# Inverse transform folded to 124 lags in plain fp32, with the even and odd parts joined on VectorE

## The edit

The table of the inverse transform has an even half (cosines) and an odd half (sines) about the centre, so a position and its mirror differ only in the sign of the odd part. The inverse now computes the even and the odd part for 124 lags each, into two halves of a bank, with one plain fp32 table (high and low parts of the table added up on GpSimd once) and the unsplit spectrum. `y_high` on ScalarE and `low_y` on GpSimd go. New are `odd_copy`, which brings the odd part of both sequences to SBUF on ScalarE, and `unfold`, two additions of 248 elements on VectorE for each 128 channels. The products get a fourth buffer, and their sums are written straight to what TensorE reads. The order is moved too: `forward(1)` stands before five of the six `u_chunk`, the third `low_w2` and all later splits of GpSimd wait for `lo2` (the end of the normalisation of tile 0), `product_sum(3, 1)` and all of sequence 3's inverse lie inside the expert loop.

```diff
         raw.close()
-        inv_hl = sb("inv_hl", [HALF, MF, 2 * LO], F32R)
-        yc, ys = sb("yc", [HALF, 2, CH]), sb("ys", [HALF, 2, CH])
-        PR = 3
+        y_f = [sb(f"y_f{s}", [HALF, MF, CH]) for s in range(2)]
+        inv_sb = sb("inv_sb", [HALF, MF, 2, HALF])
+        PR = 4
         pr = [sb(f"pr{r}", [HALF, 2, CH]) for r in range(PR)]
-        y_hi = [sb("y_hi0", [HALF, MF, CH], F32R)]
-        y_lo = [sb("y_lo0", [HALF, MF, CH], F32R)]
+        odd_sb = [sb(f"odd_sb{c}", [P, NB, HALF]) for c in range(MC)]
+        att_sb = [sb(f"att_sb{r}", [P, NB, 2, HALF]) for r in range(2)]
...
-        y_hi.append(sb("y_hi1", [HALF, MF, CH], F32R))
-        y_lo.append(sb("y_lo1", [HALF, MF, CH], F32R))
+        sb("apart", [HALF, 2 * MF, CH])
         y_sb = sb("y_sb", [P, MC, TOK])
...
                     sp.dma_start(lag_table[:], lag_dft).then_inc(lag_dft_in, 16)
+                    sp.dma_start(inv_sb[:], inv_parts.rearrange("k m (p l) -> k m p l", p=2)[:, :, :, 0:HALF]
+                                 ).then_inc(inv_in, 16)
             sp.dma_start(wo_sb[:], wo).then_inc(wo_in, 16)
...
             pool.tensor_tensor(uv_lo[:], uv_sb[:], uv_hi[:].bitcast(F32), ALU.subtract).then_inc(uv_lo_done, 1)
+            pool.wait_ge(inv_in, 16)
+            pool.tensor_tensor(inv_sb[:, :, 0], inv_sb[:, :, 0], inv_sb[:, :, 1], ALU.add).then_inc(inv_sum, 1)
...
-            def low_y(b, k):
-
-                if b >= 2 and k == 0:
-                    pool.wait_ge(inv_mm, MC * (b - 2) + MC)
-                pool.wait_ge(yhi_done, 2 * b + k + 1)
-                pool.tensor_tensor(y_lo[b % 2][:, 2 * k:2 * k + 2], (yc, ys)[k][:],
-                                   y_hi[b % 2][:, 2 * k:2 * k + 2].bitcast(F32), ALU.subtract).then_inc(ylo_done, 1)
-
-
             pool.wait_ge(rows_in, 16)
             pool.wait_ge(spec_done, 1)
             pool.tensor_tensor(spec[0:1, 0], spec[0:1, 0], row_sb[:, R_BR:R_BR + CH], ALU.add).then_inc(spec_bias, 1)
-            pool.wait_ge(g_mm, 2)
-            pool.dma_start(inv_hl[:], inv_parts).then_inc(inv_in, 16)
             low_w1(0)
             low_eo(1)
             low_w1(1)
-            low_y(0, 0)
-            low_y(0, 1)
             low_eo(2)
-            low_y(1, 0)
-            low_y(1, 1)
+            low_w1(2)
+            low_w2(0)
             low_eo(3)
-            low_w1(2)
+            low_w2(1)
             low_w1(3)
-            low_w2(0)
-            low_y(2, 0)
-            low_y(2, 1)
-            low_y(3, 0)
+
+            pool.wait_ge(lo2, 1)
+            low_w2(2)
             low_w1(4)
-            low_w2(1)
-            low_y(3, 1)
-            low_w2(2)
+            low_w2(3)
             low_w1(5)
-            low_w2(3)
             low_w1(6)
...
                     if c == 0:
-                        pe.wait_ge(inv_in, 16)
+                        pe.wait_ge(inv_sum, 1)
                     pe.wait_ge(u_act, 5 + c if 4 + c < T * MC else c + 1)
                 if c == 0:
-                    pe.wait_ge(ylo_done, 2 * b + k + 1)
+                    pe.wait_ge((yc_done, ys_done)[k], b + 1)
                 if t > 0 and half == 0 and k == 0:
-                    pe.wait_ge(y_done, MC * (t - 1) + c + 1)
-                o = bank[4 + c][:, LO * half:LO * half + LO]
+                    pe.wait_ge(unfolded, 2 * MC * (t - 1) + 2 * c + 2)
+                at = LO * k + HALF * half
+                o = bank[4 + c][:, at:at + HALF]
                 for m in (2 * k, 2 * k + 1):
-                    hi, lo = (inv_hl[:, m, LO * p:LO * p + LO] for p in range(2))
-                    yh, yl = y_hi[b % 2][:, m, P * c:P * c + P], y_lo[b % 2][:, m, P * c:P * c + P]
-                    pe.matmul(o, yh, hi, start=m == 0, stop=False, skip_group_check=True)
-                    pe.matmul(o, yh, lo, start=False, stop=False, skip_group_check=True)
-                    mm = pe.matmul(o, yl, hi, start=False, stop=m == MF - 1, skip_group_check=True)
+                    mm = pe.matmul(o, y_f[b % 2][:, m, P * c:P * c + P], inv_sb[:, m, 0], start=m == 2 * k,
+                                   stop=m == 2 * k + 1, skip_group_check=True)
                 if k == 1:
...
                 v_chunk(k)
-            for k in range(T * MC):
+            u_chunk(0)
+            forward(1)
+            for k in range(1, T * MC):
                 u_chunk(k)
...
-            forward(1)
             inverse_all(0)
...
             inverse(2, 1, MC - 1)
-            for c in range(MC):
-                inverse(3, 0, c)
...
                             prep_gate(0)
-                        if 3 <= k < 3 + MC:
-                            inverse(3, 1, k - 3)
-                        if k == 14:
+                        if 4 <= k < 4 + 2 * MC:
+                            inverse(3, (k - 4) // MC, (k - 4) % MC)
+                        if k == 17:
                             prep_att(1)
...
-            def y_high(b, k):
-                if b >= 2:
-                    act.wait_ge(inv_mm, MC * (b - 2) + MC)
-                act.wait_ge((yc_done, ys_done)[k], b + 1)
-                act.activation(y_hi[b % 2][:, 2 * k:2 * k + 2], (yc, ys)[k][:], ACT.Copy).then_inc(yhi_done, 1)
+            def odd_copy(t, c):
+
+                act.wait_ge(inv_mm, MC * (NB * t + NB - 1) + c + 1)
+                if t > 0:
+                    act.wait_ge(unfolded, 2 * MC * (t - 1) + 2 * c + 2)
+                act.activation(odd_sb[c][:].rearrange("p b l -> p (b l)"), bank[4 + c][:, LO:2 * LO], ACT.Copy
+                               ).then_inc(odd_out, 1)
...
             u_silu(2)
-            y_high(0, 0)
+            eo_high(2)
             u_silu(3)
             u_silu(4)
             u_silu(5)
-            y_high(0, 1)
-            eo_high(2)
             act.preload_act_table_set("natural_log_exp_and_others")
-            y_high(1, 0)
             w1_high(2)
             w2_high(0)
-            y_high(1, 1)
+            w1_high(3)
             eo_high(3)
-            w1_high(3)
+            w2_high(1)
+            for c in range(MC):
+                odd_copy(0, c)
             w1_high(4)
-            w2_high(1)
-            y_high(2, 0)
             w2_high(2)
-            y_high(2, 1)
+            prep_sq(0)
             w2_high(3)
-            prep_sq(0)
             prep_rstd(0)
-            y_high(3, 0)
             w1_high(5)
             prep_hi(0)
-            y_high(3, 1)
...
                             w1_high(3 + k)
+                        if 10 <= k < 10 + MC:
+                            odd_copy(1, k - 10)
                         if k == 20:
...
-                if b >= 1:
-                    dve.wait_ge(ylo_done, 2 * b - 1 + k)
+                if b >= 2:
+                    dve.wait_ge(inv_mm, MC * (b - 2) + MC)
                 dve.wait_ge(even_used, 2 * b + k + 1)
                 dve.wait_ge(odd_used, 2 * b + k + 1)
                 p = 4 * b + 2 * k
-                dve.tensor_tensor((yc, ys)[k][:], pr[p % PR][:], pr[(p + 1) % PR][:], (ALU.subtract, ALU.add)[k]
+                dve.tensor_tensor(y_f[b % 2][:, 2 * k:2 * k + 2], pr[p % PR][:], pr[(p + 1) % PR][:], (ALU.subtract, ALU.add)[k]
                                   ).then_inc((yc_done, ys_done)[k], 1)
...
+            def unfold(t, c):
+
+                n = MC * t + c
+                dve.wait_ge(odd_out, n + 1)
+                if n >= 2:
+                    dve.wait_ge(y_done, n - 1)
+                even = bank[4 + c][:, 0:LO].rearrange("p (b l) -> p b l", b=NB)
+                for h, op in enumerate((ALU.add, ALU.subtract)):
+                    dve.tensor_tensor(att_sb[n % 2][:, :, h], even, odd_sb[c][:], op).then_inc(unfolded, 1)
+
             def gated(t, c):
-                dve.wait_ge(inv_mm, MC * (NB * t + NB - 1) + c + 1)
+                n = MC * t + c
+                dve.wait_ge(unfolded, 2 * n + 2)
                 if t > 0:
                     dve.wait_ge(att_done, t)
-                dve.tensor_tensor(y_sb[:, c], bank[4 + c][:, 0:TOK], u[t][:, c], ALU.mult).then_inc(y_done, 1)
+                dve.tensor_tensor(y_sb[:, c], att_sb[n % 2][:].rearrange("p b h l -> p (b h l)"), u[t][:, c], ALU.mult
+                                  ).then_inc(y_done, 1)
...
             product_odd(2, 0)
-            for c in range(MC - 1):
-                gated(0, c)
+            product_odd(2, 1)
+            unfold(0, 0)
+            unfold(0, 1)
+            gated(0, 0)
+            unfold(0, 2)
+            gated(0, 1)
+            gated(0, 2)
             product_sum(2, 0)
-            gated(0, MC - 1)
-            product_odd(2, 1)
+            prep_h2(0)
             product_sum(2, 1)
-            prep_h2(0)
             product_even(3, 0)
             product_even(3, 1)
+            prep_rstd(0)
             product_odd(3, 0)
+            prep_xn(0)
+            product_odd(3, 1)
+            prep_lo(0)
             product_sum(3, 0)
-            prep_rstd(0)
-            product_odd(3, 1)
-            prep_xn(0)
```

(14 more changed lines are left out.)

## What the kernel has to compute

```python
h = conv(x)                                        # (32, 248, 128)
# gated unit, on the layer-normed h, d1 = 384
u, v = silu(x @ Wu.T + bu), silu(x @ Wv.T + bv)
a = rpe_net(idx)                                   # (2n, d1): one filter per channel
y = rfft(v, 2n) * rfft(a, 2n)
out = irfft(y, 2n)[:, :, :n]
h = h + (u * out) @ Wo.T + bo
# experts, on the layer-normed h
hidden = relu(x @ W1[e] + b1[e]); eout = hidden @ W2[e] + b2[e]
h = h + sum_e combine[:, e] * eout                 # combine: softmax gates, top 2 renormalised
```

## The kernel as it stood

| what | before |
|---|---|
| median of 3 runs | 182.54 us |
| lowest, highest | 181.48, 189.73 us |
| span of the profiled execution, core 7 (slowest) | 180.5 us |
| spans of the 8 cores | 176.5 to 180.5 us |
| TensorE matmul busy | 165.8 us (92%) |
| VectorE busy | 138.6 us (77%) |
| ScalarE busy | 119.1 us (66%) |
| GpSimd busy | 91.5 us (51%) |
| chain that ended last | PE 63%, DVE 20%, issue 6%, DMA 3%, ACT 3%, POOL 3% |

### One profiled run, no edit

The page is one execution under the profiler, slowest core; times in us unless marked ns, Lnnn a source line. Parts: engine busy times, 40 slices in busy tenths (PEclk is TensorE's granted clock), DMA queues, the critical chain, the costliest instruction groups (busy, mean ns, idle before and its releaser), DMA issues.

```text
span 180.5 us, 2538 instructions; the slowest of 8 cores (176.5 to 180.5 us)
## 1 busy us (share of the span) xinstructions
PE 165.8 (92%) x800; PEld 133.2 (74%) x800; DVE 138.6 (77%) x264; ACT 119.1 (66%) x214; POOL 91.5 (51%) x80
## 2 busy tenths in 40 slices
PE   7999599999987999794999999989999999999981
PEld 7336388899976578673888687858888888888871
DVE  4999946899999998688269384796898587667693
ACT  3655236988455364392588387859788888888850
POOL 8317500498849977993009717642322133332193
PEclk9999756999999999999799999999999999999999
DMA  4999930097000062000481000000000880000001
GB/s 64 289 279 234 204 110 7 0 211 241 4 0 0 0 140 98 0 0 4 112 299 45 0 0 0 2 0 0 4 0 4 171 337 0 4 2 0 0 0 56
DMA packets 3839, 13.17 MB, mean 73 GB/s; under 512 B 509, under 2 KB 1021, under 8 KB 3570
## 3 DMA queue, kind: packets, MB, share of 16 engines
q1 hardware_dynamic: 3538, 11.54, 23.3%
q0 software_dynamic: 288, 1.48, 3.6%
HBM read 12.47 MB, written 0.54 MB: 72 GB/s over the span
## 4 chain that ended last, share of the span: by engine, by line
PE 63%; DVE 20%; issue 6%; DMA 3%; ACT 3%; POOL 3%; SPq 1%; DVEq 0%; POOLq 0%; ACTq 0%
PE ps L760 7%; PE ps L756 7%; PE ps L803 7%; PE ps L757 7%; PE ps L776 7%; PE ps L777 7%; DMA row_sb<-rows 3%; DVE ys L1250 3%; DVE pr L1240 3%; DVE yc L1250 2%; DVE pr L1235 2%; PE ps L546 2%; DVE hid_lo L1426 2%; PE ps L535 2%; PE ps L639 1%
## 5 line engine op out<-in xcount | busy, mean ns | idle before, releaser
L1426 DVE TENSOR_TENSOR hid_lo<-hid,hid_hi 128x496 fp32r<-128x496 f32 x63 | 48.1, 766 | 25.8 <-ACT hid_hi L1029 23.3
L1023 ACT ACTIVATE hid<-ps,start_sb 128x496 f32<-128x496 f32 x64 | 43.3, 676 | 22.7 <-PE ps L760 17.3
L434 POOL TENSOR_TENSOR h<-h,scaled 128x496 f32<-128x496 f32 x15 | 25.5, 1703 | 56.8 <-DVE scaled L1384 56.8
L1029 ACT ACTIVATE hid_hi<-hid 128x496 fp32r<-128x496 f32 x63 | 38.5, 610 | 0.0
L756 PE MATMUL ps<-hl,w_hi 128*128 128x496 f32 x64 | 26.6, 416 | 0.0
L760 PE MATMUL ps<-hl,w_hi 128*128 128x496 f32 x64 | 25.2, 393 | 0.9 <-DVE hl L1291 0.9
L776 PE MATMUL ps<-hid_hi,w_hi 128*128 128x496 f32 (+1 forms) x68 | 25.8, 379 | 0.0
L777 PE MATMUL ps<-hid_hi,w_lo 128*128 128x496 f32 (+1 forms) x68 | 25.7, 378 | 0.0
L757 PE MATMUL ps<-hl,w_lo 128*128 128x496 f32 x64 | 24.9, 390 | 0.0
L803 PE MATMUL ps<-hid_lo,w_hi 128*128 128x496 f32 x60 | 23.7, 396 | 0.8 <-DVE hid_lo L1426 0.8
L625 PE MATMUL ps<-inv_hl,y_hi 124*128 124x248 f32 x48 | 14.3, 298 | 1.8 <-POOL y_lo L391 1.8
(11 more groups left out here) (204 smaller groups left out, 341.2 us busy)
## 6 DMA issues: line engine op xcount, KB each, us to landing
cb<-comb_dram SPq DMA_DIRECT2D x8, 496.0 KB, 8.0
w_raw<-w SPq DMA_DIRECT2D x4, 512.0 KB, 20.1
w_raw<-w SPq DMA_DIRECT2D x2, 1024.0 KB, 8.0
inv_hl<-inv_parts POOLq DMA_DIRECT2D x1, 961.0 KB, 7.4
xt<-x_t SPq DMA_DIRECT2D x2, 375.0 KB, 6.6
out_t<-h SPq DMA_DIRECT2D x2, 248.0 KB, 5.2
lag_table<-lag_dft SPq DMA_DIRECT2D x1, 480.5 KB
fwd_hl<-fwd_parts POOLq DMA_DIRECT2D x1, 480.5 KB, 11.6
```

The costliest lines, as they stand in the source:

```text
L434: pool.tensor_tensor(h2[t][:], h2[t][:], scaled[e % 2][:], ALU.add).then_inc(added, 1)
L1023: act.activation(hid[j % NH][:], bank[k % 2][:, 0:TOK], ACT.Relu, bias=col(C_B1 + k)).then_inc(hid_r, 1)
L1029: act.activation(hid_hi[j % NR][:], hid[j % NH][:], ACT.Copy).then_inc(hid_h, 1)
L1426: dve.tensor_tensor(hid_lo[k % NR][:], hid[j % NH][:], hid_hi[k % NR][:].bitcast(F32), ALU.subtract).then_inc(hid_l, 1)
```

## A guess before measuring

VectorE's path to the expert loop was taken as the bound. Savings of 6.9 us less 2.2 for unfolding open the loop 4.7 us sooner; less 1.2 inside it, 182.5 less 3.5 gives 179.0 us, range 175.2 to 182.6.

## Timing with the edit

New time over old: 1.079, so slower.

| what | before | after |
|---|---|---|
| median of all runs | 186.13 us (4 runs) | 195.94 us (4 runs) |
| lowest run | 181.48 us | 195.31 us |
| span of the profiled execution, slowest core | 180.5 us (core 7) | 193.9 us (core 5) |
| core 7 of the profiled execution | 180.5 us | 186.7 us |
| TensorE matmul / VectorE busy, slowest core | 165.8 / 138.6 us | 173.4 / 136.8 us |

The ratio is 1.079 (95% interval 1.063 to 1.094): slower, where 179.0 us was forecast. One thing is needed to read it: in each of the four executions of the new kernel one or two cores ended 5 to 9 us behind the median core, while the two executions of the kernel before that the ratio is taken from (182.54 and 181.48 us) ended too early for such a core. The median core is the cleaner measure. It went from 179.6 us (14 executions beside the experiments, 176.7 to 180.5) to 187.5 us (186.7 to 188.0), 7.9 us more.

What follows compares the result with a forecast made beforehand.

Steps and rivals of the forecast that it cites:

- most hide, and I charge 1.2 us: Inside the expert loop: the added addition, unfold operations, ScalarE copies and fp32 matmuls mostly hide, costing 1.2 us.
- The loop opens about 4.7 us sooner: Ahead of the expert loop: 6.9 us saved on VectorE's path, less 2.2 us for six unfold additions.
- The clock was read as full: Ahead of the expert loop: TensorE has gaps but its granted clock is full; no cost was set for it.
- The mechanism between GpSimd and VectorE: Ahead of the loop: GpSimd's low parts slow VectorE; removing eight gives 1.4 us at an addition, 1.0 at the subtraction.
- The cost of TensorE's own work: In the inverse: a 124-column plain fp32 product takes about 0.21 us, 48 take 10 us, against 17.3 us for split steps.
- The strongest rival: At the loop's opening: held-back splits crowd in, TensorE waits and loses clock; loop loses 8 us, 186 us; no separate chance.

## Looking back

### Why the prediction was wrong

The forecast was 179.0 us, faster by 3.5; the new kernel took 195.9 us. **The main cause of the loss is the expert loop.** From the first turn of the gates (their transpose on TensorE) to the last matmul it takes 98.8 us on core 7, before 92.7, while the turn itself comes no sooner (83.8 and 83.7 us). The loss lies where the work of tile 1 runs between the expert passes: from 95 to 115 us TensorE is busy 16.34 of 20 us at full clock, before 20.00 of 20. Two steps missed by about the same amount: the loop's price, 1.2 us forecast and 6.1 measured, and the gain ahead of it, 4.7 us forecast and none measured.

- **The step that failed: "most hide, and I charge 1.2 us" for the loop.** It was 6.1 us. The work was counted as mostly hidden, without its place in VectorE's order. VectorE owes TensorE one low part per pass of 1.36 us. Unfolding (0.72 us for each 128 channels), a gate and a scaling stand between two low parts, and the next comes 3.10 us after the last. By the trace of core 7, 3.6 of the 6.1 us are idle time of TensorE. Without the joining of tile 1 the idle time fell by 2.1 us and the stretch by 2.5 us; with the residual sum of tile 1 one pass sooner, by 1.4 and 1.8 us. About 1.5 us more are TensorE's own work: five parts of sequence 3's inverse of 0.44 us now stand behind the turn, where one of 0.69 us stood. The rest, under 1 us, is not explained.
- **The places count, and not only the work.** At full clock behind the turn the loop took 91.0 us before and 98.3 with the change (measured with TensorE's wait ahead of the projection filled, the loop unchanged). With the same side jobs three passes sooner it took 95.6 us, so 2.7 us belong to the late places. With the even half of the last inverse and the odd sum ahead of the loop again, and the rest of the old order, it took 93.2 us, another 2.4 us; these two kernels also differ ahead of the loop, so the size of that share is measured and its cause argued. The remaining 2.2 us go with the fold itself.
- **"The loop opens about 4.7 us sooner": it opened 0.2 us sooner** (74.47 against 74.68 us on core 7), and no sooner when counted from VectorE's first spectral product (37.9 us after it, before 37.8). The parts of this step came out differently. The low part that opens the loop did fall by 1.0 us, to 0.68, with GpSimd idle. But the last gate of tile 0 ended 24.1 us after the first product, before 23.6: the unfolding took the place of what was saved, and the sums of sequence 1 still took 2.05 and 1.86 us (0.99 with GpSimd idle), the first beside the low part of the forward transform's input, the second beside GpSimd's weight splits, moved up into the place of the dropped low parts. And all of VectorE's joining now stood ahead of the projection. TensorE waited 4.70 us, the granted clock fell from its level of 2.4 GHz to that of 1.2, and the projection took 5.15 us; six such records take 2.50 at full clock. With part of the wait filled by matmuls, the one core that kept its clock reached the turn 1.1 to 1.8 us ahead of the other seven. The gap is not the order's alone: with the fold in the old order TensorE was idle for 3.8 or 3.9 of the 5 us ahead of the projection, before the change for 1.3.
- **The clock was read as full and left at that.** The page showed it full ahead of the loop before the change, with TensorE's gaps short. The change made one gap long, and this the prediction did not ask. The Trainium skill, TensorE: Matmul & The Clock Gate, section "HAM oscillation — how this bites in real kernels", describes a kernel whose waits between bursts of matmuls, there for DMA, throttle the array again each time; this trace agrees, here for a wait on VectorE, with 0.63 in the stretch behind the gap.
- **The mechanism between GpSimd and VectorE was right, and bit elsewhere.** Products that read PSUM took 0.94 us in both kernels, whatever GpSimd did. The gate of the kernel before read PSUM and took 0.66 to 0.68 us; after the unfolding it reads SBUF twice, and took 1.08, 1.31 and 1.11 us beside GpSimd, 0.66 and 0.67 without it. The Trainium skill, SBUF — State Buffer, section "SBUF: two separate sides", says that a VectorE instruction with two SBUF inputs and a GpSimd instruction that reads SBUF take turns at a shared pair of ports; these rows agree.
- **The cost of TensorE's own work was right.** A plain fp32 product of 124 columns was estimated at 0.21 us; two of them take 0.44 us in the chain.
- **The strongest rival had the size and not the place.** It gave the loop a loss of 8 us, through weight splits crowding its opening. The loss is 6.1 us, but from the first matmul that reads the opening low part to the turn it took 9.3 us, before 9.0: the opening has 0.3 us of it.
- **The order, not the fold, is the larger part.** The fold with its buffers and unfolding in the old order of work took 186.1 us in an execution without a late core, 4 us above the kernel before (182.1 us). The new kernel's lowest is 195.3 us, but with two late cores; on the median core, which they leave out, it is 181.5 us with the old order, before 179.3, new 186.7. The fold was wrongly taken as a gain in itself: it saves TensorE matmuls that were not the limit, and adds VectorE work where VectorE is.

Of the 13.9 us between 182.0 us, the median of the two executions before without a late core (one that ends 5 to 9 us behind the median core), and 195.9 after, some 8 are on the median core (6.2 on core 7, whose stretches are explained above; on four other cores of the new kernel TensorE also stood still in tile 1 for 0.8 to 1.7 us, behind the load of the gates). The rest belongs to single late cores: in the profiled execution core 5 had the clock at 0.50 from 9 to 30 us and was 5.6 us late at the first product, ahead of nearly all that the change touches. With the table's load moved behind the other early loads the time did not fall on the whole, though one execution in six had no such core. What sets them off stays open. The kernel before has late cores too in 11 of 14 executions, so this part of the ratio should not be laid to the change without more runs.

### What to carry to other kernels

A side job that is slipped into a steady loop is priced by the place it takes in the order of the engine that feeds the bottleneck: compare what stands between two deliveries with the time of one pass (here 3.10 us against 1.36), not the engine's mean share. When an order is changed, leave the distance of some passes between a producer and its reader in each engine's queue; one pass too few cost 1.8 us here. And moving a reader's input from PSUM to SBUF can make it share ports with another engine.

### What the runs showed of the hardware

A wait of 4.70 us on TensorE doubled the price of what followed it, 5.15 us for 2.50. Twelve small matmuls shortened that wait to 2.0 us and the time at half clock from 6.8 to 3.4 us; with the same program on all cores, one of eight kept its clock throughout. So on this chip filling a gap in part is no sure remedy. A wait of 2.4 us ahead of the first turn dropped the clock for 3.4 us on five cores of the kernel before and left it full on three, which is 1.6 us between cores of one execution; stretches of two kernels should be compared on cores whose clock did the same.

The granted clock does not find every late core. With the fold in the old order one core made its first product at 44.8 us, the seven others at 36.2 to 37.5. Two 128x496 products by the centring matrix took it 2.02 us, as they took core 5 of the new kernel at a clock of 0.50; core 0 of the same execution needed 1.10 us for them. Yet the late core's clock reads 1.00 up to that first product. Why is open.

An additional table load of 0.48 MB stood among the first transfers. The same load put later raised the median core by 2.1 us; whether it has a part in the late cores the runs do not settle.
